# Packed queries and keys, merged score batches and four sum tiles in the front of a vision-transformer layer

## The diff under test

Queries of the first eight heads fill all 128 columns of one product; the last four heads' 64 query columns and 64 key columns go to the lower and the upper half of the array, and the first eight heads' keys fill 128 columns again. Queries sit in one bank, keys in another. ScalarE copies queries alone, eight copies a chunk; VectorE makes the keys in two passes with a mask. A batch now has both groups of heads: nine batches of four or three images, the large ones in two banks, the small ones in one. A batch's column sums go to four tiles of 32 columns. The last batch is scaled half by GpSimd, half by VectorE; the weighting of the own images' matrices goes from VectorE to GpSimd. Transposes get banks of their own, and the four orders are written anew.

```diff
+FIRST_IMAGES = 3
+BATCHES = [(0, OWN, 0)]
 for chunk in range(1, len(CHUNKS)):
     first = CHUNKS[chunk][0]
-    for i, n in ((0, OWN), (OWN, CHUNK_IMAGES - OWN)):
-        BATCHES += [(first + i, n, g, chunk) for g in range(NG)]
+    BATCHES += [(first, FIRST_IMAGES, chunk), (first + FIRST_IMAGES, CHUNK_IMAGES - FIRST_IMAGES, chunk)]
...
-        PE_ORDER = ("E0 E1 E2 T0 W2 T1 E3 Q0 T2 E4 T3 S0 Q1 E5 S1 T4 E6 S2 T5 M0 Q2 M1 E7 S3 T6 E8 S4 T7 M2 "
-                    "Q3 M3 E9 S5 T8 S6 T9 M4 Q4 C0 C1 A0 M5 S7 A1 S8 G0 G1 C3 V0 V1 M6 M7 G2 G3 M8 U0 U1").split()
-        DVE_ORDER = ("F0 B0 F1 B1 F2 F3 B2 B3 F4 S0 S1 B4 N0 N1 F5 S2 S3 B5 N2 N3 F6 S4 S5 B6 N4 N5 F7 S6 S7 B7 N6 N7 F8 S8 S9 "
-                     "B8 N8 N9 F9 S10 S11 B9 N10 S12 S13 N11 A0 N12 N13 S14 S15 N14 S16 S17 N15 N16 N17").split()
-        ACT_ORDER = ("T0 T1 Q0 T2 T3 X0 X1 Q1 T4 X2 X3 T5 X4 X5 Q2 T6 X6 X7 T7 X8 X9 Q3 T8 X10 X11 T9 X12 X13 Q4 A0 X14 "
-                     "X15 A1 X16 X17 G0 G1 V0 V1 G2 G3 U0 U1").split()
-        POOL_ORDER = "R2 R3 R4 C0 N0 N1 R5 N2 N3 R6 N4 N5 R7 N6 N7 R8 N8 N9 R9 N10 N11 N12 N13 N14 N15 N16 N17".split()
+        def score_view(b):
+            if one_bank(b):
+                return small_bank[0:R, 0:BATCH_UNITS[b] * S].rearrange("p (u n) -> p u n", n=S).unsqueeze(1)
+            return large_banks[0:R, :, 0:BATCH_UNITS[b] // 2 * S].rearrange("p b (u n) -> p b u n", n=S)
+        def by_bank(ap, b):
+            banks = 1 if one_bank(b) else 2
+            return ap.rearrange("p (b u) -> p b u", b=banks)
+        def chunk_cols(chunk):
+            first_tile, n = CHUNKS[chunk][2:]
+            return slice(cols(first_tile).start, cols(first_tile + n - 1).stop)
+        def token_range(chunk):
+            return (0, S) if chunk == 0 else (1, TOK)
+        def bank_parts(b, late_rows, chunk):
+            lo, hi = token_range(chunk)
+            width = CHUNKS[chunk][1] * (hi - lo)
+            return [view.rearrange("p (b n) -> p b n", n=hi - lo) for view in (b[:, 0:width], b[late_rows, width:2 * width])]
+        PE_ORDER = ("E0 E1 E2 T0 W2 T1 E3 T2 Q0 E4 T3 S0 Q1 T4 E5 S1 E6 T5 S2 Q2 T6 M0 M1 E7 S3 E8 T7 S4 "
+                    "Q3 T8 M2 E9 S5 A0 S6 T9 M3 M4 Q4 A1 M5 G0 S7 S8 M6 C2 C3 G1 V0 V1 G2 G3 M7 U0 U1 U2 M8").split()
+        DVE_ORDER = ("F0 B0 F1 B1 F2 B2 F3 B3 K0 F4 S0 B4 K1 N0 F5 S1 B5 N1 F6 S2 B6 K2 N2 F7 S3 B7 N3 F8 S4 B8 "
+                     "K3 N4 F9 S5 B9 N5 S6 K4 N6 S7 S8 N7 N8").split()
+        ACT_ORDER = ("T0 T1 T2 Q0 T3 X0 Q1 T4 X1 T5 X2 Q2 T6 X3 T7 X4 Q3 T8 X5 A0 T9 X6 Q4 A1 G0 X7 X8 G1 V0 V1 G2 G3 "
+                     "U0 U1").split()
+        POOL_ORDER = "R2 R3 C0 R4 N0 R5 N1 R6 A0 N2 R7 N3 R8 N4 R9 N5 N6 N7 N8".split()
...
+                def wide_heads(dst, c0):
+                    for k in range(2):
+                        last = mm(dst[:, 0:width], wqk1t[k][:, c0:c0 + 128], xt[:, k, cs], start=(k == 0), stop=(k == 1))
+                    return last
+                if chunk >= 1:
+                    pe.wait_ge(q_sb, QUERY_COPIES * chunk)
+                wide_heads(query_bank, 0)
+                if chunk >= 1:
+                    pe.wait_ge(k_sb, KEY_COPIES * chunk)
+                for k in range(2):
+                    for kind, (dst, rows) in enumerate(((query_bank, LOW), (key_bank, HIGH))):
+                        last = mm(dst[rows, width:2 * width], wqk1t[k][:, kind * D + 128:(kind + 1) * D], xt[:, k, cs],
+                                  start=(k == 0), stop=(k == 1))
+                        if k == 1 and kind == 0:
+                            last.then_inc(qk_ps, 1)
+                wide_heads(key_bank, D).then_inc(qk_ps, 1)
...
+            def scores(b):
+                first, n, chunk = BATCHES[b]
+                if b == 1:
+                    pe.wait_ge(cls_done, 2)
+                same_bank = [a for a in range(b) if one_bank(a) == one_bank(b)]
+                if same_bank:
+                    pe.wait_ge(sub_done, same_bank[-1] + 1)
                 for g in range(NG):
-                    if chunk >= 1:
-                        pe.wait_ge(qk_sb, (chunk - 1) * QK_PIECES + (g + 1) * GROUP_PIECES)
-                    for kind in range(2):
-                        dst = qk_bank[g][:, kind * width:(kind + 1) * width]
-                        mm(dst, wqk[0][0][:, 2 * g + kind, :], xt[:, 0, cs], start=True, stop=False)
-                        last = mm(dst, wqk[0][1][:, 2 * g + kind, :], xt[:, 1, cs], start=False, stop=True)
-                    last.then_inc(qk_ps, 1)
-            def scores(pair):
-                for g in range(NG):
-                    b = 2 * pair + g
-                    img, n, _, chunk = BATCHES[b]
-                    pe.wait_ge(qk_sb, QK_PIECES * chunk + GROUP_PIECES * (g + 1))
-                    if b == 2:
-                        pe.wait_ge(cls_done, 2 * NG)
-                    if b >= 2:
-                        pe.wait_ge(sub_done, b - 1)
+                    pe.wait_ge(q_sb, QUERY_COPIES * chunk + (HU, QUERY_COPIES)[g])
+                    pe.wait_ge(k_sb, KEY_COPIES * chunk + g + 1)
                     for i in range(n):
-                        c = i * HALVES * S
-                        last = mm(sc_bank[g][0:R, c:c + HALVES * S], qm[:, g, img + i, :, :].rearrange("p h n -> p (h n)"),
-                                  kt[:, g, key_image(img + i), :, :].rearrange("p k n -> p (k n)"), start=True, stop=True)
-                    last.then_inc(sc_ps, 1)
-            def sums(pair):
-                if pair == 0:
+                        dst, place = (small_bank, g * n + i) if one_bank(b) else (bank[5 + g], i)
+                        c = place * HALVES * S
+                        last = mm(dst[0:R, c:c + HALVES * S], qm[:, first + i, g * HU:(g + 1) * HU, :].rearrange("p h n -> p (h n)"),
+                                  kt[:, key_image(first + i), g * HALVES:(g + 1) * HALVES, :].rearrange("p u n -> p (u n)"),
+                                  start=True, stop=True)
+                last.then_inc(sc_ps, 1)
...
+                n = BATCH_UNITS[b] // SUM_TILES
+                for j in range(SUM_TILES):
+                    u0 = UNIT0[b] + j * n
+                    last = mm(cs_bank[j * 32:(j + 1) * 32, 0:n * S], sel[b], ex[:, u0:u0 + n, :].rearrange("p u n -> p (u n)"),
+                              start=(b == 0), stop=(b == LAST))
+                last.then_inc(cs_ps, 1)
...
-                    act.wait_ge(qk_ps, chunk * NG + g + 1)
-                    keys, queries = [qk_bank[g][:, i * width:(i + 1) * width].rearrange("p (b n) -> p b n", b=n) for i in range(2)]
-                    for half, rows in enumerate(HALF_ROWS):
-                        place = key_image(first)
-                        copy(kt[rows, g, place:place + n, half, toks[0]:toks[1]], keys[rows]).then_inc(qk_sb, 1)
-                    for h in range(HU):
-                        copy(qm[:, g, first:first + n, h, toks[0]:toks[1]], queries, head[h]).then_inc(qk_sb, 1)
+                    act.wait_ge(zeroed, 4)
+                act.wait_ge(qk_ps, 2 * chunk + 1)
+                src, late_src = bank_parts(query_bank, LOW, chunk)
+                for h in range(HU):
+                    copy(qm[:, images, h, lo:hi], src, qa_mask[h]).then_inc(q_sb, 1)
+                for i in range(WIDE_HEADS - NG * HU):
+                    copy(qm[HIGH, images, HU + i, lo:hi], src[HIGH], qa_mask[HU + i][HIGH]).then_inc(q_sb, 1)
+                for h in range(HU):
+                    copy(qm[LOW, images, HU + h, lo:hi], late_src, qb_mask[h]).then_inc(q_sb, 1)
...
+            def keys(chunk):
+                first, n, _, _ = CHUNKS[chunk]
+                lo, hi = token_range(chunk)
+                images = slice(key_image(first), key_image(first) + n)
+                if chunk == 0:
+                    dve.wait_ge(consts_in, 16)
+                    dve.wait_ge(zeroed, 4)
+                if chunk >= 3:
+                    dve.wait_ge(sc_ps, last_batch(chunk - 2) + 1)
+                dve.wait_ge(qk_ps, 2 * chunk + 2)
+                src, late_src = bank_parts(key_bank, HIGH, chunk)
+                def masked(dst, src, mask):
+                    shape = list(dst.shape)
+                    VE.tensor_tensor(dst, src.unsqueeze(2).to_broadcast(shape), mask.unsqueeze(1).unsqueeze(3).to_broadcast(shape), ALU.mult)\
+                        .then_inc(k_sb, 1)
+                masked(kt[:, images, 0:HU, lo:hi], src, ka_mask)
+                dve.wait_ge(k_sb, KEY_COPIES * chunk + 1)
+                masked(kt[LOW, images, HALVES:NU, lo:hi], late_src, kb_mask)
...
+            def last_half():
+                us = slice(UNIT0[LAST] + SPLIT, UNIT0[LAST] + BATCH_UNITS[LAST])
+                dve.wait_ge(rz_done, LAST + 1)
+                VE.tensor_tensor(ex[:, us, :], ex[:, us, :], wide(rz[:, us], S), ALU.mult).then_inc(en_last, 1)
...
+            def own_a(_):
+                pool.wait_ge(late_in, 16)
+                pool.wait_ge(en_done, 1)
```

(144 more changed lines are left out.)

103 lines of the change are left out of this document (49 added, 54 removed).

## What the kernel has to compute

```python
# tokens: 36 patches of 768 values, and a class token -> 37 tokens of D=192
h = concat([zeros, patches @ W + b], axis=1) + emb_table[:37]
# Nystroem attention, 12 heads of 16; 27 zero rows pad 37 tokens to 64 = landmarks
x = pad(layernorm(h), rows_in_front=27)
q, k, v = split(x @ w_qkv.T); q = q * 16**-0.5
attn1 = attn2 = attn3 = softmax(q @ k.T)            # 64 landmarks of 64 tokens: one token each
z = attn2.T / (max(abs(attn2).sum(-1)) * max(abs(attn2).sum(-2)))   # maxima over all images and heads
for _ in range(6):
    xz = attn2 @ z
    z = 0.25 * z @ (13 I - xz @ (15 I - xz @ (7 I - xz)))
h = h + (attn1 @ (z @ (attn3 @ v))) @ w_proj.T + b_proj
# then a transformer block: layernorm, attention, layernorm, top-2 of 8 experts (192 -> 768 -> 192)
```

## Baseline

| what | value |
|---|---|
| three timed runs | 172.93, 173.37, 174.18 us; median 173.37 |
| profiled execution | span 171.0 us on the slowest core (170.2 to 171.0 over the cores) |
| busy over the span | PE 162.3 us (95%), DVE 93.8 (55%), ACT 69.8 (41%), POOL 51.2 (30%) |
| granted TensorE clock | 0.994 to 1.000 of full speed on the eight cores |
| chain that ended last | PE 70%, DVE 13%, DMA 4%, POOL 4%, issue 3%, ACT 3% |
| embedding, L535 | 96 records for other images, 17.2 us |
| scores, L584 | 128 records, 14.6 us |
| HBM read | 16.43 MB, 97 GB/s over the span |

### Its profile

How to read it: one execution, slowest core, us unless ns; L and a number is a source line. 1 busy time by engine, 2 the same in 40 slices (tenths; PEclk the granted TensorE clock), 3 DMA queues, 4 the chain that set the end, 5 groups by cost and what they waited for, 6 DMA issues and landing times.

```text
span 171.0 us, 6327 instructions; the slowest of 8 cores (170.2 to 171.0 us)
## 1 busy us (share of the span) xinstructions
PE 162.3 (95%) x2708; PEld 144.9 (85%) x2708; DVE 93.8 (55%) x323; ACT 69.8 (41%) x192; POOL 51.2 (30%) x104
## 2 busy tenths in 40 slices
PE   7996999999999999999999998999989999999982
PEld 5786989977988788779999987978879999999982
DVE  1026355892992986977566637783576344433311
ACT  3001458437256485452433342046446144443320
POOL 8254333152341331435566626400520000000000
PEclk9999999999999999999999999999999999999999
DMA  6899863599950000000000009995000000000000
GB/s 104 240 276 314 288 150 97 140 288 306 315 236 0 4 0 0 4 4 6 0 0 0 0 9 287 308 313 198 0 0 6 0 4 2 4 0 4 0 4 27
DMA packets 7232, 16.83 MB, mean 98 GB/s; under 512 B 1362, under 2 KB 3243, under 8 KB 7212
## 3 DMA queue, kind: packets, MB, share of 16 engines
q1 hardware_dynamic: 7094, 16.49, 32.3%
q10 hardware_dynamic: 118, 0.06, 0.1%
HBM read 16.43 MB, written 0.11 MB: 97 GB/s over the span
## 4 chain that ended last, share of the span: by engine, by line
PE 70%; DVE 13%; DMA 4%; POOL 4%; issue 3%; ACT 3%; SPq 1%; DVEq 0%; ACTq 0%; POOLq 0%
PE ps L677 14%; PE ps L844 11%; PE ps L828 10%; PE ps L535 7%; PE ps L584 6%; PE ps L565 5%; PE ps L566 4%; DMA own_pos_sb<-pos_own 4%; PE ps L596 3%; PE ps L502 2%; DVE ex_sb L1054 1%; PE ps L695 1%; PE ps L749 1%; ACT qm_sb L872 1%; DVE mx_sb L1052 1%
## 5 line engine op out<-in xcount | busy, mean ns | idle before, releaser
L996 ACT ACTIVATE ht_sb<-ps,b1t_sb 128x148 f32<-128x148 f32 x48 | 15.8, 381 | 22.8 <-PE ps L828 19.8
L1253 DVE TENSOR_TENSOR ht_sb<-ht_sb,cb_sb 128x148 f32<-128x148 f32 x48 | 13.3, 310 | 19.8 <-ACT ht_sb L996 19.5
L828 PE MATMUL ps<-xm_sb,w1t_sb 64*128 64x148 f32 x288 | 21.1, 293 | 0.1
L828 PEld LDWEIGHTS ps<-xm_sb,w1t_sb 64*128 64x128 f32 x288 | 18.9, 187 | 1.6 <-issue 1.2
L844 PE MATMUL ps<-ht_sb,w2t_sb 128*64 128x148 f32 x288 | 19.9, 291 | 0.0
L844 PEld LDWEIGHTS ps<-ht_sb,w2t_sb 128*64 128x64 f32 x288 | 17.9, 137 | 0.9 <-issue 0.9
L1284 POOL TENSOR_TENSOR ex_sb<-ex_sb,rz_sb 114x304 f32<-114x304 f32 (+1 forms) x18 | 11.6, 645 | 22.0 <-DVE rz_sb L1065 22.0
L1325 POOL TENSOR_TENSOR v_sb<-x_sb,cst_sb 128x228 f32<-128x228 f32 x24 | 14.4, 634 | 11.0 <-PE ps L677 11.0
L535 PE MATMUL ps<-first_in_sb,pt_oth_sb 128*126 128x192 f32 x96 | 17.2, 328 | 0.0
L535 PEld LDWEIGHTS ps<-first_in_sb,pt_oth_sb 128*126 128x126 f32 x96 | 15.5, 188 | 1.0 <-issue 0.9
L584 PEld LDWEIGHTS ps<-kt_sb,qm_sb 128*114 128x114 f32 x128 | 14.0, 180 | 1.5 <-issue 1.0
(11 more groups left out here) (173 smaller groups left out, 261.0 us busy)
## 6 DMA issues: line engine op xcount, KB each, us to landing
w1t_sb<-w SPq DMA_DIRECT2D x8, 576.0 KB, 11.2
w2t_sb<-w SPq DMA_DIRECT2D x8, 576.0 KB, 6.9
pt_oth_sb<-pat_oth SPq DMA_DIRECT2D x8, 378.0 KB, 8.9
wqk_sb<-wqk SPq DMA_DIRECT2D x3, 192.0 KB, 7.7
pickt_sb<-pick SPq DMA_DIRECT2D x1, 512.0 KB
first_in_sb<-first SPq DMA_DIRECT2D x1, 402.0 KB, 5.8
wv_sb<-wv SPq DMA_DIRECT2D x4, 72.0 KB
wproj_sb<-wproj SPq DMA_DIRECT2D x1, 288.0 KB
```

What stands on the lines that cost most here:

```text
L828: last = mm(h_bank[hidden_bank(j + i)][:, 0:MC], w1t[rows, e, f // 2, c, :], xm[rows, c, :], start=(c == 0), stop=(c == KC - 1))
L996: nc.scalar.activation(ht[:, j % RING, :], h_bank[hidden_bank(j)][:, 0:MC], ACT.Gelu, bias=b1t[:, e, f:f + 1])\
L1253: VE.tensor_tensor(ht[:, j % RING, :], ht[:, j % RING, :], cb[:, j // FC, :], ALU.mult).then_inc(hc_done, 1)
```

## A guess before measuring

The prediction took TensorE to bound the front. Savings of 2.8, 1.0 and 1.6 us less 1.2 us given back make 4.2 us, all ahead of an unchanged inverse: 169.2 us, range 166.3 to 172.3.

## Timing with the edit

The edit saved 1.5% of the run time.

The changed kernel takes 171.0 us (170.7 to 171.19 over four runs) against 173.78 us (172.93 to 174.44) in the runs of the kernel before beside it: ratio 0.9847, 95% interval 0.9812 to 0.9883, so 2.0 to 3.3 us faster. Forecast were 169.2 us, with a range of 166.3 to 172.3, and faster by over 1%.

A forecast was written before the change was run, and what follows sets the result against it.

The forecast's parts named there:

- TensorE bounds the front: Between 40.3 and 52.4 us TensorE is busy all 12.10 us, VectorE 8.50, ScalarE 6.13, so TensorE is the limit.
- Queries and keys, 13 slots for 16, 2.8 us: Each chunk's query and key products: half-width ones partly overlap, saving 0.63 us in four chunks, 0.3 in the small first.
- The four sum tiles change TensorE's time little: Column sums in the front: going to four tiles was claimed to alter TensorE's time little; no term in the sum.
- About 1 us at the start: From 19.50 to 22.93 us the chain waits for ScalarE's ten copies; keys moving to VectorE beside them save about 1 us.
- 1.6 us in the last stretch, since it is VectorE's: From 66.0 to 73.6 us VectorE limits; two of four batches vanish with their fixed costs, saving about 1.6 us.
- 1.2 us given back for VectorE's keys: In the front, scores wait for keys behind other VectorE work and larger batches lengthen chains: a loss of 1.2 us.
- The inverse "follows unchanged": Behind the front: the whole 4.2 us gain falls ahead of the inverse, which was claimed to stay as it was.
- The strongest way to the other side: Front: late keys cost TensorE 1.5 us a chunk, half-width products don't overlap: about 176 us; slower by over 1%: 0.07.

## Looking back

### Why the forecast held in direction and range, and missed the size

The kernel became 2.7 us faster (ratio 0.9847). The main cause is TensorE's overlap in the front: the last four heads' query and key products, each of half the array's columns, run side by side, and column sums go in four quarter-width tiles. With both overlaps taken away and the rest of the change left in, the stretch from the first transpose to the spread of the maxima took 61.2 us instead of 54.6, and the kernel 177.5 us. The kernel before took 58.8 us and, beside it, 174.1 us, so what is left is slower. Putting the half-width products side by side rather than apart was worth 4.5 us of that stretch (175.4 us without it), the four sum tiles 1.7 us (172.5 us without them). Against the kernel before, TensorE's own work fell by 2.5 us in the five chunks' products for queries and keys (16.2 to 13.8) and by 2.2 us in the sums (5.3 to 3.1): 4.7 us, of which 4.2 arrived.

Point by point:

- **TensorE bounds the front.** Right. Of what was put back on it nearly all arrived: 5.1 us more for the products made the stretch 4.5 us longer, 2.1 us more for the sums 1.7 us. VectorE follows close behind: of 3.2 us added to it alone, 2.05 arrived.
- **Queries and keys, 13 slots for 16, 2.8 us.** The sum was nearly right: a chunk fell from between 3.44 and 3.60 us to 2.95, and with the small first chunk that is 2.5 us. The reckoning beneath was not. Eight half-width records took 1.00 us, as long as four alone, so they cost four slots, not five. What ate the rest is the change of width: a run of four records takes 0.99 us where four slots of 0.21 are 0.85, about 0.14 us for each switch between full and half width. (The kernel before shows 0.10 us at either end of a chunk that stands between two half-width sums.) The Trainium skill, "TensorE: Matmul & The Clock Gate", Part 3, has matmuls at different tile positions run concurrently, for little more than one matmul's time; the trace agrees, two side by side in the time of one. "TensorEngine Tiling (Array Packing)", Key Properties, in the same skill says that a change of tiling mode drains the engine; the 0.14 us fit that.
- **"The four sum tiles change TensorE's time little."** This step failed. Nine sums took 5.3 us of TensorE before and take 3.1 us now; put back to two tiles, they took 5.15 us and made the kernel about 1.4 us slower. I had seen that two tiles overlap (0.54 us against 0.76) and left out that four do so more.
- **About 1 us at the start.** It was 0.56 us, of which 0.17 lie in the first products: TensorE had had other work for most of the time that the chain of waits gave to ScalarE, and had stood idle there for only 0.36 us. A chain's stretch is not the engine's idle time.
- **1.6 us in the last stretch, since it is VectorE's.** At most half of it came. VectorE's row over the last chunk's scores, from its first maximum to its last reciprocal, did fall, from 6.8 to 5.6 us on core 0. But from that first maximum to the spread only 0.8 us went (9.4 to 8.6), and from the end of the last scores to the spread it took 6.6 us before and 7.1 us now. Behind the reciprocals VectorE now also scales half of the last batch (0.47 us), and the last column sum starts only at 68.76 us, straight behind 72 records of small products that the new order puts ahead of it, though GpSimd's half had been ready at 68.11.
- **1.2 us given back for VectorE's keys.** Of the right kind; no run measures it by itself. VectorE's load of a chunk rose from 8.4 us in 12.1 to 8.9 in 10.8, instead of falling to 8.3 in 11.4, and with one of its key passes made twice, 2.05 of the added 3.2 us arrived.
- **The inverse "follows unchanged".** This step failed too, and it is the main part of why the time is 171.0 and not near 169.2 us (0.4 us are that the kernel before took 173.8 beside it, not the 173.4 reckoned from). The front gave 4.2 us on every core, the very sum of the forecast, but by luck: 2.2 us of sums that weren't forecast stand in for what the start and the last stretch did not give. The stretch behind it took back 0.6 us on the best cores and 2.2 us on the worst. On five of eight cores the clock is at its lower level, 1.2 GHz, around the start of the inverse (granted clock 0.50 on core 1 from 74 to 78 us, where the inverse's first 96 records take 3.42 us instead of the 1.95 of core 0), and it fell during or up to 1.5 us behind a wait of 0.43 us for VectorE between short small products, where the kernel before had TensorE working throughout. Filling that wait, and one of 0.6 us some 10 us earlier, kept the clock up at that place on all eight cores of the profiled execution and shortened the stretch by 0.9 us on average. Most of the falls hang on those waits: over four executions each, 23 of 32 mean granted clocks are 0.99 or less in the changed kernel, 6 with the wait of 0.43 us filled and 4 with both. The wait isn't all there is to it: with it filled, the clock of two cores still fell near 70 us, where TensorE had been busy for over 7 us, and with it unfilled, 18 of 32 are with the half-width products apart, and only 24 of 64 with the sums in two tiles. The time with both waits filled, 170.5 us, could not be told from 171.0; its one execution with every core above 0.99 took 169.5 us.
- **The strongest way to the other side, half-width products that don't overlap and TensorE waiting 1.5 us a chunk for keys (176 us).** It did not come: the half-width products overlapped, and TensorE's only waits between the front's first transpose and the spread are 0.60 us for queries in the last batch but one and 0.43 us for the diagonal (core 0).

What stays open: the 0.6 us on cores whose clock never falls. Some 0.3 us of it lie in the first of the inverse's six rounds (4.73 us against 4.41), next to a wait of 0.26 us for which the profile names no releaser. It was not tried; with the sums in two tiles a core has no such wait, and five cores whose clock stays up need 26.0 to 26.1 us for that stretch, within 0.2 us of the kernel before. Nor were the merged batches, the keys on VectorE, the new order or the move of the weighting to GpSimd taken back by themselves. That they are together worth about nothing in the front rests on the kernel with both overlaps away: it is 2.4 us longer there than the kernel before, and its products for queries and keys alone take 2.6 us more (four chunks of 4.03 to 4.08 us instead of 3.44 to 3.60, and the small one of 2.65 instead of 2.07). One of them may gain what another loses.

### What to carry to other kernels

Where TensorE is the limit, as here, narrow products pay only side by side: put those of different column positions next to each other, and count the switches of width, since the same products set apart cost more than the padded full-width ones they replace. Going from two tile positions to four is worth a term of its own in the sum. When a front gets shorter, look at what TensorE does just ahead of the next dense stretch: here a wait of 0.43 us that wasn't there before stood at a fall of the clock that cost the slowest cores up to 1.6 us more than the best ones.

### What the runs showed of the hardware

- Two half-width float32 products in different halves of the array overlap wholly: 8 records of 252 elements in 1.00 us, 4 of them alone in 0.99 to 1.00 us.
- A switch between full-width and half-width products costs some 0.10 to 0.14 us beside the records (four full-width records of 252 elements take 0.99 us behind a switch, 0.85 us without). With four switches a chunk and no two half-width products side by side, the sixteen records took 4.03 us, against 3.44 to 3.60 us for the padded ones.
- Four quarter-width sums of 152 elements take 0.30 to 0.40 us (8 records); two half-width ones of 304 elements take 0.52 to 0.67 us (4 records).
- The clock fell to half on some cores and not on others at the very same instructions and waits (3.42 us on core 1 and 1.95 us on core 0 for the inverse's first 96 records), so one core's trace doesn't tell whether a kernel pays for it. In all four executions of the changed kernel the slowest core had a mean granted clock of 0.98 or 0.99.
